# Slot block: maxima and sums over slots on VectorE instead of TensorE, and large tiles laid out at multiples of 2048 bytes

**Trace summary.** One profiled execution on the slowest core, in us unless ns is written; L12 is line 12 of the kernel. 1 busy time (PEld: TensorE's weight loads), 2 busy tenths in 40 slices (PEclk: granted clock), 3 DMA queues, 4 the chain that ended last, 5 costly groups with the idle time before them and its releaser, 6 DMA issues. The chain is left out here.

```text
span 1475.0 us, 33716 instructions
## 1 busy us (share of the span) xinstructions
PE 1372.2 (93%) x12029; PEld 1168.2 (79%) x12029; DVE 954.2 (65%) x2374; ACT 1013.6 (69%) x2019; POOL 523.4 (35%) x510
## 2 busy tenths in 40 slices
PE   5888699899999999999999999997999999979995
PEld 5887488788888888888888888886788888757874
DVE  6998766667766766767677666554355555556555
ACT  5887588577677677676776776755788888745552
POOL 3111454322322322322323222312224555555764
PEclk9999899999999999999999999999999999999998
DMA  8200100299950000000000000004000000013336
GB/s 230 83 1 1 59 2 1 56 188 116 76 59 2 1 2 1 2 2 2 2 2 2 2 2 2 2 2 130 1 30 9 16 16 16 21 42 81 93 100 188
DMA packets 124980, 60.46 MB, mean 41 GB/s; under 512 B 41945, under 2 KB 120241, under 8 KB 124690
## 3 DMA queue, kind: packets, MB, share of 16 engines
q1 hardware_dynamic: 120274, 48.92, 18.2%
q0 software_dynamic: 4544, 9.38, 1.9%
HBM read 28.84 MB, written 29.44 MB: 40 GB/s over the span
## 5 line engine op out<-in xcount | busy, mean ns | idle before, releaser
L1349 DVE SCALAR_TENSOR_TENSOR hidden<-psU,b_cols,gelu 128x512 f32<-128x512 f32 x256 | 191.4, 750 | 170.1 <-ACT gelu L1474 101.2
L1474 ACT ACTIVATE gelu<-psG,b_cols 128x512 f32<-128x512 f32 x256 | 176.2, 689 | 109.6 <-PE psG L142 96.2
L1296 POOL TENSOR_TENSOR combine_sum<-combine_sum,combineT 128x512 f32<-128x512 f32 x48 | 63.3, 1319 | 294.8 <-ACT combineT L1488 294.8
L1325 POOL TENSOR_TENSOR dispatchT<-dispatchT,dispatch_inv 128x512 f32<-128x512 f32 x64 | 67.7, 1057 | 232.6 <-DVE dispatch_inv L1453 232.6
L1608 PE MATMUL psU<-w_down,hidden 128*64 128x128 f32 x2048 | 123.4, 273 | 0.0
L1608 PE MATMUL psDown<-w_down,hidden 128*64 128x128 f32 x2048 | 122.7, 273 | 0.0
L1861 POOL TENSOR_TENSOR probs<-probs,row_sum 128x512 f32<-128x512 f32 x64 | 66.2, 1035 | 143.7 <-DVE row_sum L1974 143.4
L1608 PEld LDWEIGHTS psU<-w_down,hidden 128*64 128x64 f32 x2048 | 113.2, 137 | 1.3 <-issue 1.2
L1608 PEld LDWEIGHTS psDown<-w_down,hidden 128*64 128x64 f32 x2048 | 113.9, 137 | 0.1
L2038 ACT ACTIVATE probs<-psS,neg_max 128x128 f32<-128x128 f32 x256 | 91.2, 383 | 22.8 <-DVE neg_max L1971 22.4
L140 PE MATMUL psG<-slots_hi,w_gate_hi 128*128 128x512 f32 x256 | 105.8, 413 | 1.1 <-ACT gelu L1474 0.6
(11 more groups left out here) (406 smaller groups left out, 3609.7 us busy)
## 6 DMA issues: line engine op xcount, KB each, us to landing
sorted_x<-empty_rows SPq DMA_DIRECT2D x1, 12736.0 KB, 75.5
tile_rows<-sorted_x SPq DMA_DIRECT2D x78, 65.0 KB, 1.9
sorted_x<-empty_rows SPq DMA_DIRECT2D x1, 4544.0 KB, 28.4
expert_ys<-expert_y SPq DMA_DIRECT2D x16, 256.0 KB, 4.9
x<-in_x SPq DMA_DIRECT2D x8, 256.0 KB, 5.2
ctx<-in_ctx SPq DMA_DIRECT2D x8, 256.0 KB, 5.3
w_gate_raw<-in_L_ffn_Wg SPq DMA_DIRECT2D x1, 2048.0 KB, 11.2
w_up_raw<-in_L_ffn_Wu SPq DMA_DIRECT2D x1, 2048.0 KB, 16.3
```

Of the source, the lines that this page charges most:

```text
L1325: pool.tensor_tensor(e[:], e[:], over(rb[:], SEQ, 2), ALU.mult).then_inc(s["eb_normed"], 1)
L1349: dve.scalar_tensor_tensor(hid[e][:, half, :], U[half][:], bcol[:, 1, 4 * ch + 2 * e + half:][:, 0:1], gel[half][:], ALU.add, ALU.mult).th ...
L1474: act.activation(gel[half][:], G[half][:], ACT.Gelu, bias=bcol[:, 0, 4 * ch + 2 * e + half:][:, 0:1]).then_inc(s["gelu"], 1)
```

**Starting point.**

- median of 3 executions: 1479.58 us (1477.27 to 1480.27)
- profiled execution, its time and span: 1476.7 us, 1475.0 us
- granted TensorE clock, mean: 0.987
- whole span, busy: PE / DVE / ACT / POOL: 93% / 65% / 69% / 35%
- slot block, about: 156 to 997 us
- VectorE, reduction of 128x512 to 128x8 (L1367), mean: 678 ns
- TensorE, sums by a ones column (L1686): 64 matmuls, 7.7 us busy

**Reference program.**

```python
x = _layernorm(x, norm_g, norm_b)
se = _layernorm(slot_embeds, slot_g, slot_b) * scale
logits = jnp.einsum('bnd,esd->bnes', x, se)
dispatch = jax.nn.softmax(logits, axis=1)                       # over the tokens
combine = jax.nn.softmax(logits.reshape(B, N, -1), axis=-1)     # over the 1024 slots
slots = jnp.einsum('bnd,bnes->besd', x, dispatch)
gate = jax.nn.gelu(jnp.einsum('besd,edf->besf', slots, Wg) + bg, approximate=False)
up = jnp.einsum('besd,edf->besf', slots, Wu) + bu
eout = jnp.einsum('besf,efo->beso', gate * up, Wd) + bd
out = jnp.einsum('bns,bso->bno', combine, eout)
```

**Modification.** The maxima over slots are made on VectorE: a transpose of `top` in blocks of 32x32, a reduction within each block, copies of the four quadrants beside one another, a second reduction, copies back to the four quadrants, and a transpose that spreads them over the partitions. The sums take the same way without the last step. The pieces are put between other VectorE instructions. x_hat goes from VectorE to ScalarE, the turned x_normed goes from a bank of psG to one of psM, at the start of chunk 1, and AHEAD makes each group of logits one chunk earlier. Small tiles are allocated first, then a filler up to a multiple of 2048 bytes, then the large ones; 32 bytes are added to the tiles that live through the whole program.

```diff
+def aligned(nc, sb, step):
+    short = -lined_up(nc) % step
+    if short:
+        sb(f"to_{step}_bytes", [P, short // 4])
...
+        self.spare = sb("spare", [P, 8])
...
-    AHEAD = ((), (), (0,), (1, 2), (3,), (4, 5), (6,), (7,))
+    AHEAD = ((), (0,), (1, 2), (3,), (4, 5), (6,), (7,), ())
+    Q = P // 32
...
+        quad = {n: sb(f"{n}_by_quadrant", [P, Q, OT // 32]) for n in ("max", "sum")}
+        dtok = sb("sum_c", [P, OT // 32])
+        mtok = sb("max_c", [P, OT // 32])
+        shift = sb("x_shift", [P, PAIRS])
+        aligned(nc, sb, 2048)
...
+            def by_quadrant(source, turned, n, op, count):
+                dve.transpose(turned[:], source).then_inc(s[n + "_turned"], 1)
+                need(dve, s[n + "_turned"], count)
+                dve.tensor_reduce(quad[n][:, 0, :], turned[:].rearrange("p (b i) -> p b i", i=32), AX.X, op
+                                  ).then_inc(s[n + "_quad"], 1)
+            def together(n, out, op, count):
+                need(dve, s[n + "_quad"], count)
+                for q in range(1, Q):
+                    last = dve.tensor_copy(quad[n][0:32, q, :], quad[n][32 * q:32 * (q + 1), 0, :])
+                last.then_inc(s[n + "_together"], 1)
+                need(dve, s[n + "_together"], count)
+                return dve.tensor_reduce(out, quad[n][0:32].rearrange("p q b -> p b q"), AX.X, op)
+            def max_quadrants(o):
...
+                by_quadrant(top[:], mb, "max", ALU.max, o + 2)
+            def max_column(o):
...
+                together("max", mtok[0:32, :], ALU.max, o + 2).then_inc(s["mtok"], 1)
+            def max_spread(o):
...
+                for q in range(1, Q):
+                    last = dve.tensor_copy(mtok[32 * q:32 * (q + 1), :], mtok[0:32, :])
...
+            def max_rows(o):
...
+                dve.transpose(mb[:].rearrange("p (b i) -> p b i", i=32), over(mtok[:], 32, 2)).then_inc(s["mb_ready"], 1)
+            def sum_quadrants(o):
...
+                by_quadrant(total[:].rearrange("p t n -> p (t n)"), top, "sum", ALU.add, o + 1)
+            def sum_column(o):
...
+                together("sum", dtok[0:32, :], ALU.add, o + 1).then_inc(s["dtok"], 1)
+            def sum_spread(o):
...
+                for q in range(Q):
+                    last = dve.tensor_copy(ra[32 * q:32 * (q + 1), :],
+                                           dtok[0:32, :].rearrange("p (t q) -> p t q", q=Q)[:, :, q])
...
+            def sum_inverse(o):
...
VectorE, in the walk over octets and chunks:
-                    if ch == 0 and has_head(o) and has_core(o):
...
-                            last = dve.tensor_scalar(xh[:, p, :], c.x[:, t, :], c.stats[:, t, 0:1],
-                                                     c.inv[:, bass.ds(t, 1)], ALU.subtract, ALU.mult)
+                    if ch == CH - 1 and has_head(o) and has_core(o):
+                        max_column(o)
+                    if done:
+                        sum_column(o - 1)
...
                         hidden(k, 0, ch, 0)
+                        if ch == CH - 1 and has_head(o):
+                            max_spread(o)
+                        if done:
+                            sum_spread(o - 1)
                         hidden(k, 0, ch, 1)
...
                         hidden(k, 1, ch, 0)
+                        if ch == CH - 1 and has_head(o):
+                            max_rows(o)
+                        if done:
+                            sum_inverse(o - 1)
                         hidden(k, 1, ch, 1)
...
+                        if ch == CH - 1:
+                            sum_quadrants(o)
                         expert_out(k, 0, ch)
-                    if ch == CH - 1 and has_head(o):
...
-                        dve.tensor_reduce(mtok[:], G0, AX.X, ALU.max).then_inc(s["mtok"], 1)
+                    if ch == CH - 1 and has_head(o) and not has_core(o):
+                        max_quadrants(o)
+                        max_column(o)
+                        max_spread(o)
+                        max_rows(o)
...
+                    if has_core(o) and has_head(o) and ch == CH - 2:
+                        max_quadrants(o)
...
             expert_out(LAST, 1, CH - 1)
+            sum_column(OCTETS - 1)
+            sum_spread(OCTETS - 1)
+            sum_inverse(OCTETS - 1)
             finish(OCTETS - 1)
...
ScalarE:
+            def x_hats(o, part):
...
+                    act.activation(xh[:, p, :], c.x[:, t, :], ACT.Identity, bias=shift[:, t:t + 1], scale=c.inv[:, t:t + 1]
+                                   ).then_inc(s["x_hat"], 1)
...
-                        act.copy(mb[:], G[1][:]).then_inc(s["mb_ready"], 1)
...
TensorE:
+                    if ch == 1 and has_head(o) and has_core(o):
...
+                            last = pe.transpose(M1[:, t, :], xn[1 - par][:, t, :], c.ident[:])
...
-                            last = pe.transpose(G1[:, t, :], xn[1 - par][:, t, :], c.ident[:])
...
-                            last = pe.transpose(G0[:, t, :], top[:, t * P:(t + 1) * P], c.ident[:])
...
-                            last = pe.matmul(U[0][:, t:t + 1], total[:, t, :], ones[:], start=True, stop=True)
...
-                            last = pe.matmul(G[1][:, t * P:(t + 1) * P], mtok[:, t:t + 1].to_broadcast([P, P]), ident_r[:],
-                                             start=True, stop=True)
```

More of the change, by code:

```diff
@@ L1199, in stage_experts0 @@
         ready_space, norm_space = sb("ready_space", [P, 3, OT]), sb("norm_space", [P, 2, D])
+        bcol = sb("b_cols", [P, 2, EH])
+        ones, warm = sb("ones_col", [P, 1]), sb("warm_col", [P, 1])
+        nm = sb("neg_max_d", [P, CH, OB])
+        rb = sb("dispatch_inv", [P, OB])
+        ra = sb("combine_inv", [P, OP])
+        quad = {n: sb(f"{n}_by_quadrant", [P, Q, OT // 32]) for n in ("max", "sum")}
[3 more added lines that the diff above has]
+        aligned(nc, sb, 2048)
         ng, nb, lnT = c.ready.ng, c.ready.nb, c.ready.lnT
         bd = sb("b_down", [P, CH, D])
-        bcol = sb("b_cols", [P, 2, EH])
-        ones, warm = sb("ones_col", [P, 1]), sb("warm_col", [P, 1])
         xh = sb("x_hat1", [P, OP, D])
@@ L1206, in stage_experts0 @@
         raw = sb("logits0", [P, CH, OT])
-        nm = sb("neg_max_d", [P, CH, OB])
         top = sb("top_over_chunks", [P, OT])
-        mtok, mb = sb("max_c", [P, OP], F32R), sb("max_c_row", [P, OT])
-        ident_r = sb("ident_rounded", [P, P], F32R)
+        mb = sb("max_c_row", [P, OT])
         eb = [sb(f"dispatchT{i}", [P, OB, SEQ]) for i in range(2)]
-        rb = sb("dispatch_inv", [P, OB])
         dn = sb("dispatch", [P, OP, P])
@@ L1215, in stage_experts0 @@
         total = sb("combine_sum", [P, OP, P])
-        ra = sb("combine_inv", [P, OP])
         sl = [[sb(f"slots_{n}{i}", [P, 2, OB, SEQ], F32R) for n in ("hi", "lo")] for i in range(2)]
@@ L1226, in stage_experts0 @@
         M = c.bank(ctx, "psM", [P, 2, 512], 2)
-        G0 = G[0][:].rearrange("p (t s) -> p t s", t=OP)
-        G1 = G[1][:].rearrange("p (t s) -> p t s", t=OP)
+        M1 = M[:, 1, :].rearrange("p (t s) -> p t s", t=OP)
         U1 = U[1][:].rearrange("p (t s) -> p t s", t=OP)
         DOWN = (DN[:], U1)
-        names = ("bd_loaded rows_loaded ones_ready ident_r aggr inv_a inv_b inv_done b_t b_ready "
-                 "x_hat x_scaled x_normed tx lnT_hi lnT_lo lb lb_max raw top_t mtok mb mb_ready "
+        names = ("bd_loaded rows_loaded ones_ready aggr inv_a inv_b inv_done shift_done b_t b_ready "
+                 "x_hat x_scaled x_normed tx lnT_hi lnT_lo lb lb_max raw max_turned max_quad max_together mtok max_spread mb_ready "
                  "shifted eb_exp eb_sum eb_inv eb_normed td d_ready sl sl_hi sl_lo ct_sub ct_ready ct_summed "
-                 "w_hi w_lo den den_inv den_gated gate up gelu hidden down eo_ready combined x_new bn")
+                 "w_hi w_lo sum_turned sum_quad sum_together dtok den den_inv den_gated gate up gelu hidden down eo_ready combined x_new bn")
         s = {n: sem("b_" + n) for n in names.split()}
@@ L1292, in sum_combine @@
                 if ch == 1:
-                    need(pool, s["den"], o)
+                    need(pool, s["sum_turned"], o)
                 else:
@@ L1309, in body @@
                     if ch == 0 and has_head(o) and has_core(o):
-                        need(pool, s["x_hat"], o + 1)
+                        need(pool, s["x_hat"], OP * (o + 1))
                         need(pool, s["sl"], 8 * o)
@@ L1341, in _ @@
             dve.wait_ge(s["inv_done"], 1)
+            dve.scalar_tensor_tensor(shift[:], c.stats[:, :, 0], -1.0, c.inv[:], ALU.mult, ALU.mult).then_inc(s["shift_done"], 1)
             def hidden(k, e, ch, half):
@@ L1362, in column_max @@
                 if n == 1:
-                    need(dve, s["top_t"], o + 1)
+                    need(dve, s["sum_quad"], o)
                 if n > 0:
@@ new lines, in max_quadrants @@
+            def max_quadrants(o):
+                need(dve, s["lb_max"], 8 * (o + 2))
```

(90 more changed lines are left out.)

**Predicted.** The prediction took TensorE to bound the slot block. Its terms, 16.4 us off TensorE plus 1.5 for x_hat, minus 1, 2 and 1.4, gave a net gain of 13.5 us: 1466 us, range 1459 to 1473.

**Effect.** Slower: a run takes 0.96% more time than it did.

The change made the kernel slower: 1492.81 us (median of 6, 1490.43 to 1493.56) against 1478.14 us for the kernel before (median of 6); the ratio is 1.0096, with a 95% interval of 1.0083 to 1.0109. The profiled execution took 1492.06 us, with a span of 1489.7 us.

The account below looks back on a forecast made before the run.

Parts of the forecast that it names:

- That TensorE is the bound, and that 2.22 us of an octet leave it with the maxima and sums: Slot block: TensorE is the bound; an octet's last chunk loses 2.22 us, 15.5 us for seven, 16.4 us with the last.
- 13.5 us had been predicted: Whole kernel: the net gain, 16.4 + 1.5 - 1 - 2 - 1.4 = 13.5 us.
- A small VectorE piece at 0.17 us: New VectorE pieces: some ten small ones, estimated at 0.17 us each, beside about 1.4 us for a transpose and a reduction.
- 0.2 us an octet for `hidden` and expert_out coming late: Each octet: late expert_out and hidden cost perhaps 0.2 us, 1.4 us in all.
- a late `hidden` in an octet's last two chunks: Every octet's last two chunks: the pieces might make hidden or expert_out late by over 2.3 us, giving 1484 us.
- Nothing for the layout: SBUF layout: counted as nothing, because no profile row separates it.
- a way to the other side: New addresses might slow each 512-column matmul by a few ns, giving 1484 us; slower overall had chance 0.07.
- x_hat's 3.47 us as a gain of 1.5 us: Each octet's start: VectorE gives up x_hat, 3.47 us, letting hidden come earlier; 1.5 us allowed for it.
- 2 us for the longer serial chain of the maxima before the first octet: Before octet 0: the serial chain delays the first slots by about 2 us.
- 1 us was predicted: The stage's end: small pieces give 1.7 us, of which 0.76 us fits an existing wait; 1 us lost.

**Why the prediction was wrong.**

**The main cause.** The kernel became slower (1492.8 against 1478.1 us) because small copies on VectorE, seven at the start of an octet (8 batches), stand still while GpSimd's instructions run: five of the seven wait, and they hold up the step `hidden` (gate times up) that TensorE waits for. In steady octets the first chunk (two experts) took 14.50 us; with the copies replaced by reductions over an axis of length one, in the same place, it took 11.79 us, and the whole kernel 1475.9 us instead of 1492.8 us. That is 2.71 us an octet, and 16.9 us in all, more than TensorE had been relieved of (2.22 us an octet). With the reductions the kernel is at 0.9975 of the kernel before.

**That TensorE is the bound, and that 2.22 us of an octet leave it with the maxima and sums: right.** From the first down projection of an octet's last chunk to the combine behind the second one, the changed kernel takes 3.50 us, where it was 5.71 us. Between two kernels of the same layout, the old one and the changed one with reductions in place of the copies, an octet falls from 102.92 to 100.88 us: 2.04 us are kept, and the rest goes in short waits. In full these two took 1485.4 and 1475.9 us: the work moved off TensorE is worth 9.5 us, where 13.5 us had been predicted.

**A small VectorE piece at 0.17 us, and 0.2 us an octet for `hidden` and expert_out coming late: this step failed.** The size is right where GpSimd is idle: a copy of 32x16 takes 0.161 us there. At an octet's start GpSimd runs five instructions of 1.05 to 1.29 us one behind the other, and there a copy takes up to 1247 ns: three take 3.06 us, four 1.98 us, and TensorE waits 1.16 and 1.03 us for `hidden`. 0.2 us was assumed, 2.71 us is what it cost. The prediction had warned of a late `hidden` in an octet's last two chunks; it came late in the first. The profile before held the warning. x_hat, one of the instructions removed, took 3.47 us for four at an octet's start. At the start of octet 1, where GpSimd was idle, the same four took 1.10 us, and in the block behind the same operation on tiles of the same shape took 1.11 us (timeline of VectorE, kernel before):

```profile
288.79 1.10 DVE L1397 TENSOR_SCALAR x_hat<-x,x_stats,x_inv 128x128 f32<-128x128 f32 x4
...
1003.51 1.11 DVE L1909 TENSOR_SCALAR ctx_hat<-ctx,ctx_stats,ctx_inv 128x128 f32<-128x128 f32 x4
```

The 3.47 us were taken as a gain, without asking why they were three times the 1.10 us. What was slow there was the place beside GpSimd (the first three of the four end at 493.10, 494.34 and 495.59 us, GpSimd's instructions at 493.01, 494.26 and 495.51 us), and the new copies were put into the same place.

The Trainium skill, "SBUF — State Buffer", section "SBUF: two separate sides", says that VectorE and GpSimd share a pair of ports: whoever starts first holds it for the whole instruction and the other waits, where VectorE's instruction is in a mode of two ports, or has two inputs in SBUF against a GpSimd instruction that reads SBUF. The traces agree: copies end with GpSimd's instructions, a copy that began 0.04 us before one of them was not held up, and a VectorE addition of two SBUF tiles took 1.58 us beside GpSimd's, against 0.70 us on average in the kernel before. The Trainium skill's "VectorE: DVE Perf Modes", section "The perf-mode tier table (the rule you actually need)", gives copies and scalar operations of float32 in SBUF the doubled mode, which needs both read ports, and reductions only the single one. The runs agree in that a reduction does not wait: 156 to 161 ns for all 24 pieces, 18 of them beside a GpSimd instruction.

**Nothing for the layout, the large tiles moved to multiples of 2048 bytes: this step failed too.** The kernel before with the layout alone took 1485.4 against 1479.4 us, 6.1 us more; a chunk of the last octet, in which no other engine's work had changed, takes 11.79 instead of 11.68 us, and with the large tiles 320 bytes behind a multiple of 2048 it takes 11.68 us again. The prediction had this as a way to the other side, and gave it no term. It was worth 6.1 us on the kernel before, 3.0 us on the changed one (1489.8 us with 320 bytes more) and 4.4 us on the one with reductions (1471.6 against 1475.9 us). It is not what turned the gain into a loss: with the same layout, and reductions for the copies, the kernel is still faster than before (0.9975).

**x_hat's 3.47 us as a gain of 1.5 us: not seen.** In the kernel before an octet's first chunk is only 0.2 us longer than one with nothing for the next octet (11.88 against 11.68 us), so there was little to win.

**2 us for the longer serial chain of the maxima before the first octet: about right.** The first gate product begins at 179.94 us instead of 178.22 us, 1.7 us later, and the second chunk of that octet at 192.29 us instead of 191.10 us.

**A loss that the prediction did not have, in octet 1.** As ScalarE now has x_hat ready early, GpSimd's two instructions for x_normed begin at 287.66 instead of 289.97 us, on top of the constants that VectorE makes once, in octet 1. Its five TENSOR_SCALARs of 128x1 there take 1.86 instead of 0.97 us, one of 128x15 takes 1.19 instead of 0.18 us, and TensorE's wait there grows from 4.7 to 7.8 us (7.8 us too in the kernel with reductions). The granted clock, down at 0.50 (1.2 GHz) from 289 us in the changed kernel, stays there until 295 us; before, it was at 0.50 from 290 to 292 us. The second chunk of octet 1 begins 3.19 us later than before. That this too is the meeting with GpSimd is read from the traces (the one of 128x15 ends at 288.95 us, GpSimd's instruction at 288.92 us) and was not tried.

**The sum.** Up to the start of octet 2 the changed kernel is 1.8 us behind; octets 2 to 6 add 1.24 us each, 6.2 us (-2.04 for TensorE's work, +0.57 for the layout, +2.71 for the copies); the last octet adds 1.2 us, and the end of the block 1.4 us, since the sums now come behind the last expert output (1 us was predicted). That makes 10.6 us. The remaining 4.1 us of the span's 14.7 us arise in the two blocks behind, whose code is the same, though their tiles lie 32 bytes further. About 2.2 us of them lie in the first 25 us, where the granted clock in four stretches of 5 us from 1008 us is 0.60, 0.71, 0.97 and 0.69, after an idle time of TensorE of 4.6 us; before, from 998 us and after 3.2 us, it is 0.66 and then three times 1.00. The length of this idle time alone does not decide it: the old kernel with the layout alone idles 3.1 us there and is granted 0.54, 0.78, 0.91 and 0.75 from 1003 us, and the one with reductions idles 4.5 us and is granted 0.50, 0.84 and then twice 1.00 from 995 us. The rest is open: the old kernel with the layout alone is also 4.0 us longer behind the last combine (483.6 against 479.6 us). Whether the 32 bytes have a part in it was not tried.

With both repaired, reductions for the copies and the large tiles 320 bytes further, the kernel takes 1471.6 us, 0.9945 of the kernel before (0.9928 to 0.9961). That lies at the upper end of the range that was given for the change itself (1459 to 1473 us), and is 5.6 us above the forecast: the two costs left out explain most of the miss, and the smaller gain of the moved work the rest.

**What to carry to other kernels.**

Before a small VectorE copy or scalar operation is put into a queue that the bounding engine waits for, look at GpSimd's timeline over the same microseconds: a copy of 0.16 us lasts until GpSimd's instruction ends, here up to 1.25 us later, while a reduction over an axis of length one does the same copy in 0.16 us. An instruction that takes three times as long in one place as in another is a sign of the place; do not book its removal as a gain, nor put others there, before that is explained. When allocation order changes with anything else, price it by itself: compare the distance of matmul starts in a stretch whose work is untouched.

**What was not expected of the hardware.**

- VectorE's single copies of 32x16 in SBUF took 161 to 1247 ns, by what GpSimd did. 24 reductions of the same data took 156 to 161 ns, 18 of them beside GpSimd instructions.
- Where tiles begin in SBUF changes TensorE's pace with nothing else changed: with the large tiles at multiples of 2048 or of 1024 bytes a chunk takes 11.79 us, with them at 320 bytes behind a multiple of 2048 it takes 11.68 us. The Trainium skill, "SBUF — State Buffer", section "SBUF: two separate sides", says that on the engines' side only the pair shared by VectorE and GpSimd causes contention, and TensorE waits for nobody. Whether the slower pace is a wait at all, and for what, no run here shows. By the measurements the pace does hang on the address.
